# A decoder's two mixers on eight cores: masks of the maxima on TensorE, stacks in six transfers, and a new order of the work

**Trace summary.** The page is one execution under the profiler, slowest core; times in us unless marked ns, Lnnn a source line. Parts: engine busy times, 40 slices in busy tenths (PEclk is TensorE's granted clock), DMA queues, the critical chain, the costliest instruction groups (busy, mean ns, idle before and its releaser), DMA issues. The chain is left out here.

```text
span 597.3 us, 9809 instructions; the slowest of 8 cores (575.5 to 597.3 us)
## 1 busy us (share of the span) xinstructions
PE 408.9 (68%) x3339; PEld 240.7 (40%) x3339; DVE 353.9 (59%) x1111; ACT 231.7 (39%) x467; POOL 174.8 (29%) x204
## 2 busy tenths in 40 slices
PE   5324466266987988969699499999976427833753
PEld 3112233123343434423244497787755203521222
DVE  3223286389687898957472269889863762245212
ACT  1144336144766574645366233334322003400230
POOL 1044255244233222211000159888831000000000
PEclk9756557567899899998799699999979755975587
DMA  6455566357353112111100271111110200000000
GB/s 198 90 152 151 167 170 164 107 151 259 111 143 98 61 37 69 40 54 46 37 2 1 46 214 31 41 54 36 54 45 1 57 33 27 15 14 27 1 1 9
DMA packets 43632, 45.00 MB, mean 75 GB/s; under 512 B 3636, under 2 KB 36646, under 8 KB 43200
## 3 DMA queue, kind: packets, MB, share of 16 engines
q1 hardware_dynamic: 43008, 42.19, 24.9%
q10 hardware_dynamic: 576, 2.20, 1.1%
HBM read 38.59 MB, written 5.70 MB: 74 GB/s over the span
## 5 line engine op out<-in xcount | busy, mean ns | idle before, releaser
L1124 DVE CUSTOM_DVE_ANT_0 m_masked_out<-m_ring,m_maskq 128x256 bf16<-128x256 f32 x256 | 90.9, 420 | 42.1 <-PE m_ring L1269 41.3
L1014 ACT ACTIVATE m_E<-m_Sc 128x1024 f32<-128x1024 f32 x64 | 62.5, 1021 | 47.4 <-PE m_Sc L1299 47.4
L421 PE MATMUL c_L<-held_c_phi,c_xT 128*128 128x128 f32 x512 | 64.3, 281 | 0.7 <-ACT c_xT L297 0.7
L421 PEld LDWEIGHTS c_L<-held_c_phi,c_xT 128*128 128x128 f32 x512 | 62.9, 197 | 3.5 <-ACT c_xT L297 1.1
L963 ACT ACTIVATE m_W<-m_W,m_bs 128x128 f32<-128x128 f32 (+1 forms) x128 | 46.5, 443 | 23.3 <-POOL m_W L900 23.3
L1269 PE MATMUL m_ring<-m_bk,m_bq 48*128 48x256 bf16 x256 | 27.5, 309 | 40.1 <-DMA m_bk<-m_b_parts 28.3
L318 ACT ACTIVATE c_E<-c_L 128x1024 f32<-128x1024 f32 x32 | 32.8, 1024 | 52.2 <-PE c_L L430 50.2
L355 DVE TENSOR_REDUCE c_M<-c_L 128x128 bf16<-128x1024 f32 x32 | 38.7, 1209 | 17.1 <-PE c_L L421 17.1
L900 POOL TENSOR_TENSOR m_W<-m_W,m_future 128x1024 f32<-128x1024 f32 x16 | 37.7, 2354 | 35.7 <-DMA m_W<-gates_g_dram 35.7
L280 POOL TENSOR_TENSOR c_half_sum<-c_E 128x512 f32<-128x512 f32 x32 | 40.5, 1266 | 17.8 <-ACT c_E L318 16.1
L1299 PE MATMUL m_Sc<-m_maskk,held_identb 128*128 128x512 bf16 x128 | 42.6, 418 | 0.0
(11 more groups left out here) (296 smaller groups left out, 763.1 us busy)
## 6 DMA issues: line engine op xcount, KB each, us to landing
m_W<-gates_g_dram SPq DMA_DIRECT2D x8, 1024.0 KB, 7.8
m_W<-gates_g_dram SPq DMA_DIRECT2D x8, 512.0 KB, 10.2
c_We<-in_c_W SPq DMA_DIRECT2D x16, 256.0 KB, 2.9
m_b_parts<-m_bparts SPq DMA_DIRECT2D x8, 384.0 KB, 3.0
m_a_parts<-m_aparts SPq DMA_DIRECT2D x8, 192.0 KB, 4.0
m_bq<-m_b_parts SPq DMA_DIRECT2D x16, 96.0 KB
m_bk<-m_b_parts SPq DMA_DIRECT2D x16, 96.0 KB
m_xT<-in_xT SPq DMA_DIRECT2D x4, 256.0 KB, 7.0
```

What stands on the lines that cost most here:

```text
L421: mm = pe.matmul(L[:, u % RING, b, :], xT[:, b, tt * P:(tt + 1) * P], phi[:, c * P:(c + 1) * P], start=b % 4 == 0, stop=True, skip_group_c ...
L1014: act.activation(E[:, (2 * g + kt) % 4, :, :], Sc[:, i, :].rearrange("p (j q) -> p j q", j=GJ), ACT.Exp, scale=SCALE).then_inc(pair_free[i ...
L1124: ins = dve.tensor_tensor_reduce(masked_out[:, i, c, :], src[:, c * S:c * S + S], maskq[:, qt, :], 1.0, -BIG, ALU.add, ALU.max, accum_out= ...
```

**Old kernel.**

| | us |
|---|---|
| time, median of 3 runs | 602.68 (599.61 to 602.98) |
| span of the profiled execution, slowest core | 597.3 |
| spans of the eight cores | 575.5 to 597.3 |
| median of die 0 and of die 1 | 585.5 and 590.3 |
| busy over the span: TensorE, VectorE, ScalarE, GpSimd | 408.9, 353.9, 231.7, 174.8 |

**Computes.**

```python
# L0_attn, an mLSTM with 8 heads, keys of 8, values of 16 (its quadratic form is used by the kernel)
m_new = jnp.maximum(f_t + m, i_t)
C = f_act * C + i_act * (k_t outer v_t);  n = f_act * n + i_act * k_t
h_t = (qs @ C) / (jnp.maximum(jnp.abs(qs @ n), jnp.exp(-m_new)) + 1e-06)
...
h_norm = (h - mu) * jax.lax.rsqrt(var + EPS) * ln_w + ln_b
y = (jax.nn.sigmoid(x @ Wog.T) * h_norm) @ Wout.T
# L0_xattn, 16 heads of 8, over the context
score = jnp.einsum('bhqd,bhkd->bhqk', q, kk) / jnp.sqrt(jnp.float32(HD))
score = jnp.where(mask == 0, -jnp.inf, score)
weights = jax.nn.softmax(score, axis=-1)
out = (weights @ v) @ wo.T + bo
```

**Patch.**

- The maxima: TensorE adds the mask to the scores with a product by the identity, and VectorE takes a plain maximum over two heads at once.
- The stacks: the parts are stored in such an order of slots, one of them twice, that a stack is loaded by 6 transfers and not by 12; the first mixer's parts are stored by 4 transfers, cross-attention's by 2.
- The gates' maxima are broadcast once per batch, over 256 columns; the causal add for the second half of keys reads columns 128 to 255 and writes the other 128.
- The head norm: GpSimd works out `(1 + gate) * ln_w` and `(1 + gate) * ln_b` ahead of it, and VectorE has four instructions.
- Loads at the start are placed by the order, and the memsets of the values' tiles go from VectorE to GpSimd.
- The order: an operation of a batch has a start, plus a pace per chain, and the work is sorted by their sum.

```diff
-MIXER_ORDER = """ b.key2:-1 a.head_norm:3 g.project:6 g.store:5 b.k:2 a.gates:5 ... """
-LAG = {op: int(lag) for op, lag in (entry.split(":") for entry in MIXER_ORDER)}
+STARTS = {
+    "g.masks0": 0, "g.project0": 107, "g.scan0": 142.2, "a.qk0": 854.9, "g.turn0": 872.8, "a.split0": 877.8,
...
+    "a.scores1": 1117.4, "a.scores2": 1124.4, "a.outputs0": 1163.6, "a.scale0": 1171.6, "a.gates0": 1190.9,
...
+    "a.apply0": 1319.5, "a.load0": 1368.9, "b.x_turn0": 1392.2, "b.k0": 1392.5, "g.x0": 1401.5, "b.q0": 1409.1,
+    "b.split1": 1434, "b.split0": 1434.8, "b.split2": 1463.3, "b.value0": 1541.1, "b.max0": 1579.5, "b.max1": 1600.8,
...
+    "b.max7": 1711.5, "b.max_row0": 1738.2, "b.store0": 1797.2, "b.key0": 1839, "b.load0": 1858.9, "b.key1": 1880.8,
...
+    "b.output0": 2172.2, "b.apply0": 2274.6,
+}
+PACE = {"a": (0, 130.3, 262.5, 385.5, 522.4, 652.9, 780.7, 968.4),
+        "b": (0, 173.2, 346.4, 519.1, 697.3, 870.8, 1047.5, 1224), "g": (0,)}
+class MixerOrder:
+    def __init__(self, banks, pairs):
+        placed = sorted((start + PACE[op[0]][b], at, op, n, b)
+                        for at, ((op, n), start) in enumerate(zip(MIXER_PLAN, STARTS.values()))
+                        for b in range(1 if op.startswith("g.") else B))
+        self.work = [(op, n, b) for _, _, op, n, b in placed]
...
+def stack_blocks(sp, dst_q, dst_k, half, q, k, landed):
+    at = slice(HALF * half, HALF * half + STACK)
+    (part, _), (row, _), (_, n) = k.ap
+    sp.dma_start(dst_k[at].rearrange("p h n -> p (h n)"), AP(k.tensor, k.offset, [[part, 3], [row, 2 * HD], [1, n]]))\
+        .then_inc(landed, 16)
+    q = q.rearrange("c d n -> (c d) n")
+    for rows, src in ((SQUARE, q[HD:3 * HD].unsqueeze(0).broadcast_to([2, 2 * HD, n])), (CORNERS, q[0:2 * HD])):
+        at = slice(HALF * half + rows.start, HALF * half + rows.stop)
+        sp.dma_start(dst_q[at].rearrange("p h n -> p (h n)"), src).then_inc(landed, 16)
...
                     sp.dma_start(W[b % NW][:, :, 0:S], g.broadcast_to([P, NH, S])).then_inc(g_in[b % NW], 16)
-                    sp.dma_start(W[b % NW][:, :, S:S + P],
-                                 g[:, :, P:S].broadcast_to([P, NH, P])).then_inc(g_in[b % NW], 16)
...
+                def scale_rows(b, n):
...
+                    pool.tensor_scalar(sg[:, b % 2], sg[:, b % 2], 1.0, None, ALU.add).then_inc(opened, 1)
+                    pool.wait_ge(opened, b + 1)
+                    for row, dst in ((lnw, lnws), (lnb, lnbs)):
+                        pool.tensor_tensor(dst[:], sg[:, b % 2], row[:, :].unsqueeze(1).broadcast_to([P, TT, D]),
+                                           ALU.mult).then_inc(scaled, 1)
...
                 def maxima(b, n):        # VectorE
                     for half in range(2):
-                        for c in range(2):
-                            col = PAIRS * half + 2 * g + c
-                            ins = dve.tensor_tensor_reduce(masked_out[:, i, c, :], src[:, c * S:c * S + S],
-                                                           maskq[:, qt, :], 1.0, -BIG, ALU.add, ALU.max,
-                                                           accum_out=mx[:, qt, col:col + 1])
-                        ins.then_inc(done, 1)
+                        col = PAIRS * half + 2 * g
+                        dve.tensor_reduce(mx[:, qt, col:col + 2], src.rearrange("p (c k) -> p c k", c=2), AX.X,
+                                          ALU.max).then_inc(done, 1)
...
                 def maxima(b, n):        # TensorE
...
+                    for dst, done in banks:
+                        pe.matmul(dst, identb[:, :], maskq[:, qt].unsqueeze(1).broadcast_to([P, 2, S]), start=False,
+                                  stop=True, skip_group_check=True).then_inc(done, 1)
```

More of the change, by code:

```diff
@@ L17 @@
 from concourse import mybir
+from concourse.bass import AP
 F32 = mybir.dt.float32
@@ L41 @@
 STACK = sum(n for _, n, _ in BLOCKS) * HD
+A_SLOTS, B_SLOTS = 5, 7
+SQUARE, CORNERS = slice(0, 4 * HD), slice(4 * HD, STACK)
 SCALE = float(HD) ** -0.5
@@ L605 @@
 PAIR_USES = {"a.scores": [""], "b.key": [".0", ".1"]}
[L608 to L619, removed]
+def stack_blocks(sp, dst_q, dst_k, half, q, k, landed):
[13 more added lines that the diff above has]
+        self.work = [(op, n, b) for _, _, op, n, b in placed]
+        self.bank = ring_uses([(f"{op}{n}{u}", b) for op, n, b in self.work for u in RING_USES.get(op, [])], 0, banks)
+        self.pair = ring_uses([(f"{op}{n}{u}", b) for op, n, b in self.work for u in PAIR_USES.get(op, [])], 0, pairs)
 def mixers(nc, x_all, w, held):
@@ L630, in mixers @@
     APAIRS = NH // 2
+    R = APAIRS * DQ
     EPS_H = 1e-6
@@ L633, in mixers @@
     NB, NW = 3, 3
-    LOADS = 12
+    LOADS = 6
     with ExitStack() as ctx:
@@ L657, in mixers @@
         den, aden = sc.sb("den", [P, TT, NH]), sc.sb("aden", [P, TT, NH])
+        lnws, lnbs = sc.sb("lnws", [P, TT, D]), sc.sb("lnbs", [P, TT, D])
         ahn, ahT = sc.sb("ahn", [P, TT, D]), sc.sb("ahT", [P, S])
         ht, nta = NormTiles(Scope(nc, ctx, "mh")), NormTiles(Scope(nc, ctx, "ma"))
-        a_dram = [nc.dram_tensor(f"m_a_parts{i}", (PARTS, P, S), BF16).ap() for i in range(2)]
+        a_dram = [nc.dram_tensor(f"m_a_parts{i}", (4, A_SLOTS, R, S), BF16).ap() for i in range(2)]
         bwq, bwk, bwv, bwo, bbo = (held[f"b_{n}"] for n in ("wq", "wk", "wv", "wo", "bo"))
@@ L682, in mixers @@
         ntb = NormTiles(Scope(nc, ctx, "mb"))
-        b_dram = [nc.dram_tensor(f"m_b_parts{i}", (2, PARTS, P, S), BF16).ap() for i in range(NB)]
+        b_dram = [nc.dram_tensor(f"m_b_parts{i}", (2, B_SLOTS, HALF, S), BF16).ap() for i in range(NB)]
         bank_full = [sc.sem(f"bank_full{i}") for i in range(BANKS)]
@@ L705, in mixers @@
         WEIGHTS_IN = 16 * len(weights)
[L707 to L714, removed]
+        order = MixerOrder(BANKS, PAIRS_OF_BANKS)
         def bank_use(op, b, part=""):
-            return step_of(op, b).bank[(op if op[-1].isdigit() else op + "0") + part]
+            return order.bank[(op if op[-1].isdigit() else op + "0") + part, b]
         def pair_use(op, b, part=""):
-            return step_of(op, b).pair[op + part]
+            return order.pair[op + part, b]
         def wait_bank_free(eng, op, b, part=""):
@@ L744, in walk @@
         def walk(ops):
[L746 to L749, removed]
+            for op, n, b in order.work:
+                if op in ops:
+                    ops[op](b, n)
         def tiles(b, tt=0, n=TT):
@@ L774, in _, with masks_of_b, contexts, load_x @@
                     load_xT(n)
-                sp.dma_start(gates.gb[:, :], w["a_gb"]).then_inc(gates.bias_in, 16)
-                held.load(sp, "b")
                 for dst, src in weights:
                     sp.dma_start(dst[:], src).then_inc(weights_in, 16)
+                def masks_of_b(b, n):
+                    held.load(sp, "b")
+                def contexts(b, n):
+                    sp.dma_start(ctxT[:], w["ctxT"].rearrange("b d n -> d b n")).then_inc(ctx_in, 16)
+                    for i in range(NB):
+                        for half in range(2):
+                            row = HALF * half + STACK
+                            sp.dma_start(bk[i][row:row + 1], w["ones_row"]).then_inc(b_stack_in[i], 16)
+                def load_x(b, n):
+                    sp.dma_start(x_all[:], w["x"]).then_inc(x_in, 16)
                 def maxima_of_gates(b, n):
@@ L800, in store_a @@
                 def store_a(b, n):
                     sp.wait_ge(a_parts_done, b + 1)
-                    sp.dma_start(a_dram[b % 2].rearrange("c p n -> p c n"), aparts[:]).then_inc(a_stored, 16)
+                    for i in range(4):
+                        slots = slice(0, 3) if i < 2 else slice(1, 5)
+                        sp.dma_start(a_dram[b % 2][i, slots].rearrange("c p n -> p c n"),
+                                     aparts[R * i:R * i + R, slots]).then_inc(a_stored, 16)
                 def load_a(b, n):
-                    sp.wait_ge(a_stored, 16 * (b + 1))
+                    sp.wait_ge(a_stored, 64 * (b + 1))
@@ L807, in load_a @@
                     need(sp, p_done, 4 * (b - 1))
                     settle(sp, spare)
-                    R = APAIRS * DQ
                     for half in range(2):
[L811 to L820, removed]
+                        q, k = (a_dram[b % 2][2 * t + half, t:t + 3 + t].rearrange("c (d h) n -> c d (h n)", d=DQ)
+                                for t in range(2))
@@ L822, in store_b @@
+                        stack_blocks(sp, aq[b % 2], ak[b % 2], half, q, k, a_stack_in[b % 2])
                 def store_b(b, n):
                     sp.wait_ge(b_parts_done, b + 1)
-                    sp.dma_start(b_dram[b % NB].rearrange("t c p n -> p (t c) n"),
-                                 bparts[:].rearrange("p t c n -> p (t c) n")).then_inc(b_stored, 16)
+                    for half in range(2):
```

(60 more changed lines are left out.)

74 lines of the change are left out of this document (33 added, 41 removed), and 6 rows, old and new, of the table STARTS.

**Outcome.** Change in run time: +5.6%.

The kernel took 628.4 us (median of 4 runs, 626.58 to 630.92) against 602.8 us before. The ratio is 1.056, with a 95% interval from 1.048 to 1.064: 25.6 us slower.

The account below looks back on a forecast made before the run. It took VectorE and TensorE together to bound the steady stretch and chains of waits the filling. Periods -17 us, filling -12 us and drain +3 us gave 602.7 - 26 = 577 us, range 553 to 600.

Parts of the forecast that it names:

- the sizes of the work that moved: In the mixers, per batch: VectorE loses 14.0 us and gains 9.7 us; TensorE gains 5.3 us, nearer 3.4 at full clock.
- VectorE's maxima: Per batch of cross-attention: 16 plain reduces of 512 elements, 9.7 us in place of 14.0 us, so 4.3 us less.
- TensorE's masks: Per batch: 16 added products of 512 columns at 0.33 us each, 5.3 us, nearer 3.4 us at full clock.
- The shorter head norm: On VectorE in the mixers: perhaps 0.9 us less work, beside the 4.3 us saved on the maxima.
- the masks bring nothing: Steady stretch: work moves between two near-full engines, so the masks alone leave the period near 25 us, TensorE its limit.
- I take the seven periods 2.5 us shorter each: Periods between cross-attention batches, 25.3 us before: the new order shortens each by 2.5 us, -17 us in all.
- the first mixer's TensorE work would fill the first 130 us: Start of the mixers, where half the time is idle: the first mixer's TensorE work moves there and leaves later periods.
- the pace numbers of the order: Paces in the new order: the first mixer at 130 units against 173 for cross-attention, so it runs ahead.
- Filling: Start of the mixers, waits for stores, loads and gate rows: 12 us shorter by fewer transfers, less gate traffic, moved memsets.
- the drain: End of the mixers: forecast 3 us longer.
- The rival of the prediction: Added TensorE work and a bad bank-ring order block TensorE: period 2 us longer, filling unchanged, about 617 us; slower, chance 0.09.

**Why the prediction was wrong.**

The forecast was 577 us, 26 us faster; the kernel took 628.4 us, 25.6 us slower. The main cause is the rebuilt order. The order alone, in the kernel before, takes 635.8 us, ratio 1.057; with all other parts of the change and the old order, with one causal add moved up to fit them, the kernel takes 606.4 us, ratio 1.013; the whole change has 1.056. From one batch's row of maxima to the next it is 25.3 us before, 28.8 us with the order alone, 26.3 us with all but the order and 29.8 us after: the order adds 3.5 us to each of seven periods, with the other parts or without. (These are the slowest cores; over all eight the four kernels have 24.6 to 25.5, 28.0 to 28.8, 26.2 to 26.7 and 28.9 to 29.9 us.) The reason that the trace of the kernel after shows is that the new order projects a batch's queries right behind the wait for the stack of the batch before, so that each period holds a whole trip through DRAM.

- **What was right: the sizes of the work that moved.** VectorE's maxima were forecast at 9.7 us per batch and are 81.7 / 8 = 10.2; TensorE's masks at 5.3 us and are 44.5 / 8 = 5.6. The shorter head norm gave VectorE 0.3 us per batch, from 16.8 to 14.3 us in all, and not 0.9.
- **What was nearly right: the masks bring nothing.** The forecast said that work moves from one near-full engine to another. With the masks alone on TensorE the kernel takes 607.2 us against 600.7. With the old order and the other parts TensorE is busy 93.6 of 103.0 us at a clock of 0.98 in the later periods, and VectorE's freed time brought nothing. The move was taken as neutral; it costs 1% there and about 2% in the new order (1.035 with the masks back on VectorE against 1.056).
- **The step that failed: "I take the seven periods 2.5 us shorter each".** They became 4.4 us longer each, 29.8 instead of 25.3 us, 31 us in all, of which the order is 3.5 us each. Its reason, that the first mixer's TensorE work would fill the first 130 us and leave the later periods, did not come about: up to the first row TensorE is busy for 70.1 us, not 63.1, and 7.0 us of that are the new masks; behind it 44 of the first mixer's 128 score products are still to come, where it was 60. That step read the pace numbers of the order as if they were times, and took it that TensorE's work could fill its idle time wherever the list puts it. What the trace of before showed, 28.3 us of TensorE's waits for stacks loaded from DRAM, was not priced in the new order at all. From a batch's projection its split, store, load and landing take 37.4, 34.1 and 30.3 us while both mixers run and about 25 us later, and the lists of TensorE and of the queue of transfers are worked in order. The new order puts the next projection right behind the wait for the present stack, so these trips can't overlap: the periods are 38.8, 35.5 and 31.7 us, then 25.5 to 27.2 us. In the kernel before a trip of 33.2 us lay in a period of 27.2 us. The new order also puts the first mixer's store behind the wait for a row of maxima: its parts were ready at 123.8 us and left at 134.5 us. Where one entry of the old list was moved, the projection behind the first maxima of the batch before, the kernel took 607.7 us against 597.7, ratio 1.016, and its period was 26.8 us.
- **Where it is seen.** Between the first maxima of batches 0 and 3, where both mixers run, the kernel before takes 80.3 us with 19.6 us of TensorE idle, after 105.9 us with 32.1 us; with the order put back 79.1 us with 9.5 us. So 22.6 of the 26.9 us between the last two are idle time of TensorE. The waits for cross-attention's stack inside this part are 4.9, 17.8 and 1.9 us. TensorE's granted clock falls with the idle time: it is 0.87 in the kernel with the order put back and 0.77 in the kernel after, where about the same products take 4.3 us longer. By the Trainium skill, "TensorE: Matmul & The Clock Gate", section "HAM oscillation — how this bites in real kernels", waits on transfers between groups of products let the clock fall back. The trace agrees, with those two clocks, and within the longest wait the granted clock was 0.50:

```profile
137.00:145.80 8.80, 0.00 (x0) 0.00 (x0) 0.00 (x0) 0.20 (x1) 0.42 (x1) 0.50 0.45 154
```

- **Filling and drain.** Filling was to be 12 us shorter. The first maxima come 6.7 us earlier (107.0 against 113.8), but the first batch's row only 1.5 us (131.9 against 133.4). From the last row to the first work of the mixture of experts it is 29.4 us, not 27.1: the drain, forecast 3 us longer, is 2.3 us longer. The profiled spans add up: -1.5 + 31.1 + 2.3, and -3.9 us behind the mixers, is 28.0 us.
- **The rival of the prediction.** The strongest way to the slower side was a period longer by 2 us, from a bad order and added work, at 617 us with a chance of 0.09. It was the right way at half its size.

How one wait replaces another: with projection, splits, store and load of cross-attention placed earlier in the new order, TensorE's waits for that stack fell from 37.9 to 9.3 us and the four later periods from 106.3 to 94.3 us, but the first three grew to 118.4 us, 41.8 us of them ahead of the first mixer's scores, and the time was 630.2 us. With the first mixer's store and load placed earlier as well it was 667.9 us, and with these alone 690.3 us: cross-attention's store then stands behind a wait for GpSimd in the same queue. More than half of what these two lost is there by the first row: it comes at 175.6 and 169.6 us, not at 138.0 (only cross-attention's placed earlier) and 131.9 us (the kernel after), and with both placed earlier a period is 28.0 us, shorter than the 29.8 us of the kernel after. Where such a wait is held the Trainium skill says in "DMA: Bandwidth & Descriptors", section "Anatomy of one DMA — SWDGE (gpsimd) path": the transfer engines wait for no semaphore; the wait is the issuing sequencer's, ahead of dispatch. The trace agrees: with the first mixer's transfers alone placed earlier cross-attention's store left 1.8 us after the store that had waited, 17.6 us after its own parts were ready, and the queue stood 108.1 us at such stores.

What stays open: that the loss comes from the order is shown, and that TensorE spends it waiting for stacks in the overlap of the two mixers. That the place of the projection is the whole of the order's loss is not shown: moved in the old list it cost 10 us (1.5 us of the 3.5 in each period), and moved back in the new list it brought nothing. Which set of places would cure it is open too; no run with the new order came below 622.3 us, and a queue of its own for each mixer was not tried. Why a trip takes up to 37.4 us in the overlap was not tested. In the longest one the stack could be used 20.1 us after its last load was issued (from 125.7 to 145.8 us), with 2 MB of weights of the next stage under way from 130.9 us on; the kernel with the order put back loads them at 130.6 us and has no such wait inside these periods but one of 1.9 us.

**What to carry to other kernels.**

When data goes through DRAM between two uses on one engine, measure that round trip and count, for every in-order list on its way, what stands between its steps: a period can't be shorter than a round trip that begins behind the wait for the one before it. Work taken off one full engine and laid on another that is as full brought nothing here, though both sides were sized well. What a move in a queue does to the filling has to be looked at apart from what it does to the period. A new order is not priced by its intended pace: look for the waits that end last in the old trace, and ask of each where the new list puts its producer, its transfer and its consumer.

**What the runs showed of the hardware.**

- The landing of a stack is slow beside its size. In the kernel after the last loads were issued by 254.0 us and TensorE's wait for them ended at 265.5 us; in between the transfer engines were busy at a share of 0.19, with 57 GB/s:

```profile
254.20:265.40 11.20, 7.00 (x60) 3.38 (x58) 5.20 (x12) 4.18 (x9) 0.00 (x0) 0.98 0.19 57
```

  The Trainium skill, "DMA: Bandwidth & Descriptors", section "Rules for kernel authors", says that a leading broadcast of c copies confines a transfer to at most c engines; the query stack has one of 2. A share of 0.19 is some 3 engines' worth of 16, but of all transfers in that stretch together, so it neither shows nor excludes that one transfer is confined so. That this sets the landing was not tried.
- An issue itself can be slow. With only the first mixer's transfers placed earlier, a pair of its query loads took 1.17 us to issue behind four loads, and 4.85 us behind ten in a row, six of them cross-attention's. That the transfers under way cause it is likely but was not tried:

```profile
112.73 1.17 SPq L629 DMA_DIRECT2D m_aq<-m_a_parts  x2
...
138.77 4.85 SPq L629 DMA_DIRECT2D m_aq<-m_a_parts  x2
```

- The new maximum, 512 elements to 2, takes VectorE 685 ns; the one of the mixture of experts, 1024 elements to 128, takes 1209 ns. Half the input is not half the time, though the shapes of the outputs differ too.
